# Attention by key: scores by token only for the maxima, weights made transposed in PSUM

## The diff under test

For each batch of 512 tokens, the scores by token are now computed only to take their maxima. The heads are split in four groups of 32 rows of queries and keys, so that kbig has 154 or 308 columns, and each group's product uses 32 rows of TensorE. The maxima are transposed and copied to SBUF. Then the scores are computed a second time, with keys on the partitions: pieces of 77 or 103 key columns by 512 tokens, for four groups into four banks, and a second product with a matrix of -1 subtracts the maxima in PSUM (and a third adds the mask in layer 2). ScalarE takes the exponential of four banks at once, from PSUM to SBUF. Two products per group, each with 32 output rows in its column group, give the weighted values and the sums of weights already transposed; VectorE divides them and they are projected. No weights and no outputs are transposed any more. VectorE's other work moves: what stood between tiles stands after a maximum or between the two batches. The core of the diff (of the functions for TensorE and VectorE only the new lines):

```diff
-BANKED = [4, 6, 6]
+GROUPED = [2, 4, 4]
+PIECES = [[(0, 77), (77, 154)], [(0, 103), (103, 206), (206, 308)], [(0, 103), (103, 206), (206, 308)]]
+UNITS = [(0, t, (0, 1, 2, 3)) for t in range(4)] + [(1, t, g) for t in range(4) for g in ((0, 1), (2, 3))]
+ROUNDS = [0, 4, 10]
...
+                pieces = PIECES[a]
+                n_keys = GROUPED[a] * SK
+                keys = W("neg0" if a == 0 else "neg1")
+                sums = W("vmask0" if a == 0 else "vmask1").rearrange("p (c d) -> p c d", c=len(pieces))
+                negkeys = negsel[:].rearrange("p h k -> p (h k)")
+                def rows_of(g):
+                    return slice(32 * g, 32 * g + 32)
+                def scores(u):
+                    b, t, groups = UNITS[u]
+                    n = len(UNITS) * a
+                    if u == 0:
                         pe.wait_ge(s.kbig_ready, B * (a + 1))
+                        pe.wait_ge(s.qT_ready, 2 * a + 1)
                         if masked:
                             pe.wait_ge(s.mask_ready, 1)
+                    elif u == 1:
+                        pe.wait_ge(s.qT_ready, 2 * a + 2)
+                        pe.wait_ge(s.v_read, B * (a + 1))
+                    elif u < 4:
+                        pe.wait_ge(s.scores_read, n + u - 1)
+                    else:
+                        pe.wait_ge(s.scores_read, n + u)
+                    tok = tile(TB * b + t)
+                    bank = [6, 7] if b else [4 * (t % 2) + g for g in groups]
+                    for i, g in enumerate(groups):
+                        ins = nc.tensor.matmul(ps[:, bank[i], 0:n_keys], qT[rows_of(g), tok], kbig[a][rows_of(g), b, :],
+                                               start=True, stop=not masked)
                     if masked:
+                        for i, g in enumerate(groups):
+                            ins = nc.tensor.matmul(ps[:, bank[i], 0:n_keys], maskT[:, tok], negkeys, start=False, stop=True)
                     ins.then_inc(s.scores_ready, 1)
+                def turn_maxima(b):
+                    pe.wait_ge(s.scores_read, len(UNITS) * a + (4, 12)[b])
+                    for t in range(TB):
+                        ins = nc.tensor.transpose(ps[:, (5, 7)[b], tile(t)], smax[b][:, t, :], ident)
+                    ins.then_inc(s.mT_psum, 1)
+                def keys_by_queries(b, p):
+                    c0, c1 = pieces[p]
+                    n = ROUNDS[a] + b * len(pieces) + p
+                    if b == 0 and p == 0:
+                        pe.wait_ge(s.scores_read, len(UNITS) * a + 3)
+                    else:
+                        pe.wait_ge(s.exp_ready, n)
+                    for g in range(4):
+                        nc.tensor.matmul(ps[0:c1 - c0, g, :], kbig[a][rows_of(g), b, c0:c1], qT[rows_of(g), b * S:(b + 1) * S],
+                                         start=True, stop=False)
+                def less_maxima(b, p):
+                    c0, c1 = pieces[p]
+                    if p == 0:
+                        pe.wait_ge(s.mT_ready, 2 * a + b + 1)
+                    for g in range(4):
+                        ins = nc.tensor.matmul(ps[0:c1 - c0, g, :], keys[rows_of(g), c0:c1], mT[b][rows_of(g), :],
+                                               start=False, stop=not masked)
+                    if masked:
+                        for g in range(4):
+                            ins = nc.tensor.matmul(ps[0:c1 - c0, g, :], negkeys[:, c0:c1], maskT[:, b * S:(b + 1) * S],
+                                                   start=False, stop=True)
+                    ins.then_inc(s.shifted_psum, 1)
+                def weigh(b, p):
+                    c0, c1 = pieces[p]
+                    pe.wait_ge(s.exp_ready, ROUNDS[a] + b * len(pieces) + p + 1)
+                    if b == 0 and p == 0:
                         pe.wait_ge(s.v_read, B * (a + 1))
+                    if b == 1 and p == 0:
+                        pe.wait_ge(s.o_ready, 2 * a + 1)
+                    for g in range(4):
+                        nc.tensor.matmul(ps[rows_of(g), 4, :], vbig[a][0:c1 - c0, b, p, rows_of(g)], eT[0:c1 - c0, p, g, :],
+                                         start=(p == 0), stop=(p == len(pieces) - 1))
+                def add_weights(b, p):
+                    c0, c1 = pieces[p]
+                    for g in range(4):
+                        ins = nc.tensor.matmul(ps[rows_of(g), 5, :], sums[0:c1 - c0, p, :], eT[0:c1 - c0, p, g, :],
+                                               start=(p == 0), stop=(p == len(pieces) - 1))
+                    ins.then_inc(s.od_psum, 1)
+                def project(b):
+                    pe.wait_ge(s.o_ready, 2 * a + b + 1)
+                    for t in range(TB * b, TB * b + TB):
+                        out = ps[:, 6 + b, tile(t % TB)]
+                        row_bias(out, bname, start=True, stop=False)
+                        if resid is not None:
+                            nc.tensor.matmul(out, resid[:, tile(t)], ident, start=False, stop=False)
+                        ins = nc.tensor.matmul(out, oT[:, tile(t)], W(wname), start=False, stop=True)
+                    ins.then_inc(s.rows_psum, 1)
+                last = len(pieces) - 1
+                for u in range(4):
+                    scores(u)
+                keys_by_queries(0, 0)
+                turn_maxima(0)
+                scores(4)
+                less_maxima(0, 0)
+                scores(5)
+                scores(6)
+                for p in range(1, len(pieces)):
+                    keys_by_queries(0, p)
+                    less_maxima(0, p)
+                    weigh(0, p - 1)
+                    scores(5 + 2 * p)
+                    add_weights(0, p - 1)
+                    scores(6 + 2 * p)
+                for u in range(7 + 2 * last, len(UNITS)):
+                    scores(u)
+                keys_by_queries(1, 0)
+                turn_maxima(1)
+                weigh(0, last)
+                add_weights(0, last)
+                less_maxima(1, 0)
+                for p in range(1, len(pieces)):
+                    keys_by_queries(1, p)
+                    less_maxima(1, p)
+                    if p == 1:
+                        project(0)
+                    weigh(1, p - 1)
+                    add_weights(1, p - 1)
+                weigh(1, last)
+                add_weights(1, last)
+                project(1)
...
             def attention(a):
-                H = HEADS[a]
-                W_all = H * SK
-                full = W_all // P * P
-                def exps(t):
-                    for j in range(n_banks(a)):
-                        act.wait_ge(s.scores_read, first_bank(a) + n_banks(a) * t + j + 1)
-                        part = probs[t % 2][:, BANKED[a] * j * SK:min(BANKED[a] * (j + 1), H) * SK]
-                        nc.scalar.activation(part, part, ACT.Exp).then_inc(s.exp_ready, 1)
-                def copies(t):
-                    g = NT * a + t
-                    act.wait_ge(s.pT_psum, g + 1)
-                    parts = [(c, min(c + 4, full // P), P) for c in range(0, full // P, 4)]
-                    parts.append((full // P, full // P + 1, W_all - full))
-                    for n, (c0, c1, rows) in enumerate(parts):
-                        ins = nc.scalar.activation(pT[t % 2][0:rows, c0 * P:c1 * P],
-                                                   ps[0:rows, 3 + c0 // 4, (c0 % 4) * P:(c0 % 4 + c1 - c0) * P], ACT.Copy)
-                    ins.then_inc(s.pT_ready, 1)
-                def turned(t):
-                    g = NT * a + t
-                    act.wait_ge(s.oT_psum, g + 1)
-                    nc.scalar.activation(oT[:, tile(t)], ps[:, 7, 0:P], ACT.Copy).then_inc(s.oT_ready, 1)
-                for t in range(NT + 2):
-                    if 1 <= t <= NT:
-                        copies(t - 1)
-                    if t >= 2:
-                        turned(t - 2)
-                    if t < NT:
-                        exps(t)
+                n_pieces = len(PIECES[a])
+                for b in range(B):
+                    act.wait_ge(s.mT_psum, 2 * a + b + 1)
+                    nc.scalar.activation(mT[b][:], ps[:, (5, 7)[b], :], ACT.Copy).then_inc(s.mT_ready, 1)
+                    for p, (c0, c1) in enumerate(PIECES[a]):
+                        n = ROUNDS[a] + b * n_pieces + p
+                        act.wait_ge(s.shifted_psum, n + 1)
+                        if b == 1:
+                            act.wait_ge(s.od_psum, n - n_pieces + 1)
+                        nc.scalar.activation(eT[0:c1 - c0, p, :, :], ps[0:c1 - c0, 0:4, :], ACT.Exp).then_inc(s.exp_ready, 1)
...
+            own.go(nc.gpsimd.memset(smax[0][:], 0.0))
+            own.go(nc.gpsimd.memset(smax[1][:], 0.0))
...
-                    nc.gpsimd.tensor_tensor(kbig[a][:, b, :, :], bc(k.unsqueeze(1), [P, HEADS[a], SK]),
```

(133 more changed lines are left out.)

112 lines of the change are left out of this document (11 added, 101 removed), and 4 rows, old and new, of the table COLUMNS.

## The program it belongs to

```python
q, k, v = x @ Wq, ctx @ Wk, ctx @ Wv            # split into heads
s = einsum('bnhd,bmhd->bhnm', q, k) * scale
s = where(mask, -inf, s)                        # layer 2 only
a = softmax(s, axis=-1)                         # over 77 keys
o = einsum('bhnm,bmhd->bnhd', a, v)
out = o.reshape(b, n, 128) @ Wo + bo            # then norm or residual
```

## The kernel as it stood

| what | value |
|---|---|
| time, median of 3 (lowest, highest) | 488.69 us (488.24, 491.46) |
| span of the profiled execution | 484.9 us |
| PE busy, VectorE busy, ScalarE busy, GpSimd busy | 352.2, 363.8, 206.1, 65.0 us |
| scores, matmul records (L420) | x128, 53.1 us busy, mean 510 ns |
| weights transposed, matmul records (L431) | x200, 29.1 us |
| weights times values, matmul records (L448) | x400, 48.7 us |
| VectorE maxima (L1165), subtractions (L1168) | 35.3, 35.8 us |
| ScalarE exponentials (L786), copies of weights (L794) | 33.8, 28.6 us |
| first attention: first maximum to last norm statistics | 30.28 to 69.67 us |
| second attention, the same | 284.13 to 339.84 us |
| third attention, the same | 406.80 to 466.98 us |
| half of y scaled, four VectorE instructions (L1069) | 1.11 us at 140.28; 4.17 us at 141.66 |

### Its profile

The page is one execution under the profiler, slowest core; times in us unless marked ns, Lnnn a source line. Parts: engine busy times, 40 slices in busy tenths (PEclk is TensorE's granted clock), DMA queues, the critical chain, the costliest instruction groups (busy, mean ns, idle before and its releaser), DMA issues. The chain is left out here.

```text
span 484.9 us, 5562 instructions
## 1 busy us (share of the span) xinstructions
PE 352.2 (73%) x1962; PEld 214.1 (44%) x1965; DVE 363.8 (75%) x977; ACT 206.1 (42%) x307; POOL 65.0 (13%) x61
## 2 busy tenths in 40 slices
PE   2968889959874667656445689997860196999875
PEld 2737665934361010100113447786320163777643
DVE  6687960687989979899588856775489876577875
ACT  3034315003413989888346234444256103454410
POOL 4292013260045000000000100000000000000000
PEclk9999979977986998978859889999895589898879
DMA  8200000000000000000000000000000000000001
GB/s 309 78 1 0 2 2 0 1 0 0 1 2 0 0 2 0 1 0 1 1 0 1 0 2 0 1 1 0 2 0 0 0 0 0 2 2 0 1 0 43
DMA packets 3225, 5.54 MB, mean 11 GB/s; under 512 B 174, under 2 KB 2427, under 8 KB 3195
## 3 DMA queue, kind: packets, MB, share of 16 engines
q1 hardware_dynamic: 3198, 5.20, 2.9%
HBM read 4.67 MB, written 0.52 MB: 11 GB/s over the span
## 5 line engine op out<-in xcount | busy, mean ns | idle before, releaser
L634 PE MATMUL ps<-wide,wpad 128*32 128x512 f32 x308 | 50.2, 713 | 36.1 <-ACT wide L874 35.9
L968 POOL TENSOR_TENSOR rstd<-veps,minus_half 128x4 f32<-128x4 f32 x22 | 22.3, 1015 | 400.6 <-DVE veps L1052 400.6
L420 PE MATMUL ps<-kbig,qT 128*128 128x308 f32 (+1 forms) x128 | 53.1, 510 | 3.2 <-DVE probs L1168 1.7
L874 ACT ACTIVATE wide<-wide 128x2048 f32<-128x2048 f32 (+1 forms) x27 | 48.8, 1838 | 13.7 <-DVE wide L1418 13.2
L448 PEld LDWEIGHTS ps<-vbig,pT 128*128 128x128 f32 (+2 forms) x400 | 46.5, 191 | 15.1 <-ACT pT L794 13.0
L448 PE MATMUL ps<-vbig,pT 128*128 128x27 f32 (+3 forms) x400 | 48.7, 273 | 6.0 <-ACT pT L794 5.6
L794 ACT ACTIVATE pT<-ps 128x512 f32<-128x512 f32 (+1 forms) x80 | 28.6, 437 | 49.5 <-PE ps L431 49.5
L786 ACT ACTIVATE probs<-probs 128x308 f32<-128x308 f32 (+1 forms) x64 | 33.8, 529 | 32.1 <-DVE probs L1168 32.1
L1418 DVE TENSOR_SCALAR wide<-qT,textT 128x512 f32<-128x512 f32 x104 | 45.8, 510 | 1.1 <-ACT wide L874 0.7
L1165 DVE TENSOR_REDUCE smax<-ps 128x4 f32<-128x308 f32 (+1 forms) x64 | 35.3, 552 | 14.9 <-PE ps L420 8.4
L634 PEld LDWEIGHTS ps<-wide,wpad 128*32 128x32 f32 x308 | 6.7, 116 | 77.8 <-ACT wide L874 77.6
(11 more groups left out here) (257 smaller groups left out, 632.9 us busy)
## 6 DMA issues: line engine op xcount, KB each, us to landing
blob<-blob_dram SPq DMA_DIRECT2D x2, 896.0 KB, 9.9
blob<-blob_dram SPq DMA_DIRECT2D x1, 640.0 KB, 6.1
blob<-blob_dram SPq DMA_DIRECT2D x1, 580.0 KB, 7.1
x_sb<-x_dram SPq DMA_DIRECT2D x1, 512.0 KB, 4.3
out_dram<-x_sb SPq DMA_DIRECT2D x2, 256.0 KB, 2.3
blob<-blob_dram SPq DMA_DIRECT2D x1, 443.5 KB, 5.0
blob<-blob_dram SPq DMA_DIRECT2D x1, 416.0 KB, 4.7
maskT_words<-mask_dram SPq DMA_DIRECT2D x1, 77.0 KB
```

The source lines that it names most:

```text
L420: ins = nc.tensor.matmul(out, qT[:, tile(t)], kbig[a][:, b, h0:h1, :], start=True, stop=not masked)
L634: ins = nc.tensor.matmul(ps[32 * j:32 * j + 32, 5 + b, :], wpad[:, ROWS - 1 - i:ROWS - 1 - i + 32], hid[g % 2][:, j, :], start=(i == 0), s ...
L874: nc.scalar.activation(hid[g % 2][:, 0:k, :], pre[g % 3][:, 0:k, :], ACT.Tanh).then_inc(s.tanh_ready, 1)
```

## Forecast, written ahead of the run

TensorE was taken to bound the attentions. Near plus 1, plus 2 and minus 6 us for the three attentions, and minus 5 and minus 2 from GpSimd's kbig, made minus 10 together: 478 us, range 463 to 494.

## On the chip

The kernel now needs 1.1% more time.

The kernel got slower by 1.1%: the ratio to the kernel before is 1.0113 (95% interval 1.006 to 1.0167), where the forecast was 2% faster. The four executions took 492.81, 495.57, 500.33 and 502.25 us, against a median of 488.47 us before. The profiled execution took 492.81 us, its span is 491.0 us.

A forecast was written before the change was run, and what follows sets the result against it.

The forecast's parts named there:

- division, projection and rows: Third attention, a term of its sum of 54 us: division, projection and rows together at 5.5 us.
- each set of four products: Attentions: four 32-row or 32-column products running side by side, taken at 1.1 us a set, in row groups too.
- Row and column groups run side by side: Attentions: four split products overlap on TensorE; the trace showed it for column groups, and row groups were assumed alike.
- The strongest rival: Row-group products don't run side by side, 3 us a set, 560 us; slower by over 1% had chance 0.18.
- The work between the batches delays the last division: Third attention: the rounding put between the batches delays the last division by 3 us.
- the first was to end near plus 1: First attention: ends near plus 1 us against the kernel before, given without terms.
- The second was to be plus 2: Second attention: ends near plus 2 us, with the mask as unsplit products.
- its price for the mask: Second attention: the mask as unsplit products, about 7 us more.
- The third was to be minus 6: Third attention: terms sum to 54 us against 60.2, so minus 6.
- The head: Third attention's start: four maxima, transposes, copy, one set of products and an exponential, 11.5 us.
- 22 sets: Third attention after the head: 22 of the 24 sets of four products, 23.5 us.
- GpSimd's smaller kbig: kbig shrinks to a quarter and holds VectorE back less: minus 5 us ahead of a ScalarE-bound stretch, minus 2 earlier.

## Looking back

### Why the prediction was wrong

**The main cause: the reciprocal.** The step that failed is a term of the forecast's sum for the third attention, "division, projection and rows" of the second batch, 5.5 us, in which the reciprocal had no price of its own. It took 8.5 us, from the reciprocal's start to the end of the last norm statistics (464.00 to 472.50). The reciprocal over 128x512 takes 3.36 us of that, six times in the kernel, 20.1 us in all; the multiplication behind it takes 0.69 and a copy of the same shape 0.68, so 2.7 of the 3.0 us that were missing are the reciprocal's. The rows that would have told it stood in the trace of the kernel before: 205 ns for 8 columns, 258 for 16, and 0.38 us for the 36 columns of another reciprocal there, so 6.1 ns for each further column (122 ns over 20 columns), from which 512 columns come to 3.3 us. The kernel before had tokens on the partitions and divided by 8 or 16 sums along the columns, 64 or 128 columns in an attention's eight instructions. The change has the tokens along the columns, and each sum repeated on the partitions of its head: 1,024 columns in two instructions.

The change took 1.0113 times as long as the kernel before, where about 0.978 was forecast, 3.3% between them. With a copy in place of the reciprocal (the division is then left out) the ratio was 0.9988, 6 us less. With idle products, ones times ones, in TensorE's pauses in both, the copy brought 1.013 to 0.978. With idle products as long as the waits, the kernel with its reciprocal took 1.0168, and its three attentions took 11.1 us more than with the copy and the shorter idle products, at nearly the same clock. The Trainium skill, "VectorE: DVE Perf Modes", section "First, the fixed hardware budget", says that a reciprocal runs as an iterative division with a repeat count of 8. The trace fits that: the reciprocal takes several times as long as a copy of its shape, 3.36 against 0.68 us.

**The second part, not in the forecast: the granted clock.** The forecast took 1.1 us for each set of four products everywhere. The trace shows 1.11 us at a granted clock of 1.00 and 1.9 to 2.0 behind pauses (2.04 at 0.51), and the clock of the first attention fell from 0.97 to 0.77. Pauses of this length are new: in the attentions before, TensorE's longest wait was 1.60 us; now it waits for VectorE's division at each attention's end (7.4 us in the first, 4.2 in the second, 8.9 in the third) and, in the first, for maxima that stand behind other VectorE work. Once the copy was in, filling the pauses with idle products (the fills) brought another 2.1% (0.9988 to 0.978, about 10 us); with the reciprocal in place it brought nothing (1.013 with short fills, 1.0168 with fills as long as the waits). So here the clock showed in the time only once the waits were short, and neither edit alone brings the whole loss back. Copy and fills together land at 478 to 479 us in three of four executions (485.9 in the other). That this is the time that was forecast is partly luck: the kernel leaves the division out there, and the terms that were too high and too low, told below, cancel.

**Row and column groups run side by side: right.** The strongest rival was that they don't, at 3 us a set and 560 us in all. Eight records of 512 columns took 1.11 us in row groups and 1.04 to 1.07 in column groups. The Trainium skill, "TensorE: Matmul & The Clock Gate", section "Why this matters for your kernels", gives 3.07 times for four row groups of 512 columns. The trace agrees, by an estimate: two full products of 462 columns took 1.55 us, which makes 3.4 us for four of 512, and 3.4 / 1.11 is 3.1.

**The work between the batches delays the last division: right in kind, low in size.** VectorE's work that the change put between the two batches was priced at 3 us of delay in the third attention. There the sums ended at 459.26 and the reciprocal began at 464.00, 4.7 us. In the first attention, for which the forecast gave no terms, it was 3.3 us (65.59 to 68.86). With the division moved ahead of that work the ratio was 1.0084, not measurably better than 1.0113.

**Each attention.** Told in us against the kernel before, the first was to end near plus 1, without a sum, and came to plus 11.1: one reciprocal at its end (2.75 us came back with the copy alone), and most of the clock's loss. With copy and fills it is plus 2.8. The second was to be plus 2 and was plus 5.4; with copy and fills plus 1.2. That does not show its price for the mask right: the mask's unsplit products, priced at 7 us, were busy 12.9 us in the profile after, and no run takes them alone. The third was to be minus 6 and was minus 5.4, which is luck, as its terms show. The head, up to the end of the first exponential, took 10.0 us for 11.5, and from there to the end of the last sums 31.5 for 34, which made good most of the 3.0 and 1.7 us that division and delay took too much. (Its 22 sets at 1.1 us would have been 24.2 and not 23.5, which changes little.) With copy and fills it is minus 9.9.

**GpSimd's smaller kbig: about right.** Minus 5 ahead of the second layer's tanh and minus 2 earlier were forecast. From the first half of y scaled to the second group of four instructions ahead of the tanh it is 8.7 us (147.51 to 156.20) where it was 14.3 (140.28 to 154.58), 5.6 less: kbig took 3.14 us instead of 9.43 there, half of y 2.47 instead of 4.17, and the four VectorE instructions behind it 1.67 instead of 4.59. The whole stretch between the first and the second attention got 7.5 us shorter and the one ahead of the first 2.4. No run isolates it.

**Not forecast: 4.3 us between the second and the third attention,** in code that the diff doesn't touch. The granted clock is 0.73 there instead of 0.77, and one group of twelve records of layer 2's feed-forward part took 7.11 us instead of 5.42. The idle products that the kernel before has there ran slowly then (ten records in 4.47 us) and nearly closed the pause behind them (0.34 us left); after, they begin earlier against the norm statistics, end sooner (ten records in 3.76 us) and leave 2.03 us. That this is why the clock fell is argued from the two traces, not tested; the stretch was as long (71.4 us) with the copy and the fills, so neither edit touches it.

**What stays open.** The fills with the reciprocal in place shortened the attentions of the profiled execution by 5.9 us in all, and its span by only 0.1, because the stretches between them grew by 2.9 and 2.8 us; how much of the clock's gain is given back in this way in general was not separated. The stretch between the first and the second attention, which none of the edits touches, took 206.5 to 211.8 us in the profiled executions of the changed kernel and its variants, so a few microseconds read from two profiles there prove nothing. A faster division that is still a division was not tried.

### What to carry to other kernels

A change of layout changes the shapes of the small operations too: before a division moves from 16 columns to 512, take its cost per column from two shapes in the trace, and not from another operation of the same shape. Where split products run side by side, TensorE can finish early and wait, as it did here; price the products at both levels of the clock that the trace shows, and look for the new pauses. Filling the pauses with idle products paid here only once the waits themselves were short. Work that is put between two halves delays the second half's chain when it ends after that chain's input is there.

### What the runs showed of the hardware

- The reciprocal's time grows by 6.1 to 6.6 ns for each column: 53 ns from 8 to 16 columns, 122 from 16 to 36, and (3355 - 258) ns over 496 columns is 6.24. A copy or product of 512 columns from PSUM takes 0.68 to 0.69 us in all.
- Four products in row groups took 1.11 us at a granted clock of 1.00 and 2.04 us at 0.51, about the lower of its two levels (1.2 of 2.4 GHz). Behind waits of 1.2 to 1.7 us in the first attention the sets took 1.9 us, from 45 to 55 us, with TensorE busy for 9.1 of the 10 us.
- Beside GpSimd's four multiplications over 128x1232 (9.43 us), four VectorE instructions over 128x512 took 4.59 us; a like group took 1.68 us right after, and in the changed kernel, where GpSimd's four took 3.14 us, the first group took 1.67.
